# A graph network kernel whose edge sort is built up in another order

## The chip, the cores and the metric

The kernel runs on one core of a Trainium2 chip. The time is device microseconds from start to end, the median of three runs. A NeuronCore has five engines with instruction streams of their own, each in order: TensorE (PE in the rows, its weight loads PEld), VectorE (DVE), ScalarE (ACT), GpSimd (POOL) and SyncE (SP), which here only issues transfers. A name with a q at its end (SPq, POOLq) is the issuing side of an engine. Transfers run on 16 DMA engines beside them. Semaphores tie the streams together.

## The reference

Six layers of message passing over 5000 nodes with 128 features and 165 000 edges that come sorted by destination, and a layer norm at the end:

```python
C = 0.5 * (cos(edge_weight * PI / 10) + 1) * (edge_weight <= 10) * (edge_weight >= 0)
for l in range(6):
    W = (ssp(edge_attr @ mlp_w1[l] + mlp_b1[l]) @ mlp_w2[l] + mlp_b2[l]) * C[:, None]
    msg = (h @ conv_w1[l])[src] * W
    agg = segment_sum(msg, dst, 5000)
    h = h + ssp(agg @ conv_w2[l] + conv_b2[l]) @ lin_w[l] + lin_b[l]
return layernorm(x + h)
```

`ssp(x)` is softplus(x) minus log 2. All data is float32.

## The kernel before

**Units and windows.** The edges are worked on in 323 units of 512 edges (four tiles of 128). 23 units in a row are a period or window; there are 14. In every layer the source rows of a unit must be fetched. For 13 of the 23 units GpSimd gathers them from DRAM ("near" units). The edges of the first ten units of a window are sorted once, ahead of the layers, by the block of 125 source nodes that they read, into 10 sorted units of 512 slots and one spill unit. TensorE can then fetch source rows by a product with a 0/1 matrix (`pick`). The layers read what the sort left in DRAM: `slot_attr` (turned edge attributes), `slot_pick`, `slot_hots` (who adds to which node, times the cutoff), `near_hot` (the same for near units).

**The preparation** is what the change touches. Its stages in the program before:

1. SP loads weights, the destination, length and source lists, and a row of window bases (L513 to L523). DVE clears a tile `zeros`, makes constants and waits for all five list loads with one semaphore (`loads`).
2. The x product: for ten groups of 500 nodes, PE multiplies x by the first layer's weight, ACT copies the result (`xf_now`, L773), and it is split into three bf16 parts `xf_parts` by ACT and DVE in turns (L775, L916, L778, L919); ACT stores it to `xf_rows` for the gathers (L776). At its end SP copies x into `h_dram` and clears the slots of two windows (`slot_rows<-zeros`, L537).
3. DVE turns lists into floats, finishes the cutoff (L937 to L941) and the relative destinations (`dst_rel`, L943), and ranks the edges of window 0: `rank` (L958 to L964), `rank_pairs` (L968 to L982), `rank_slots` (L986 to L1008). PE sums over partitions between these steps (`sums`, `spills`).
4. The main stage follows a hand-made list `prep_order`, which all engines walk in the same order. Its beats are the 140 sorted units. In a beat the list has a load of attributes (`load`, SP, L549) for the unit three ahead; `rec` (PE turns the attributes, ACT copies them beside their metadata into one of four `rec` buffers, L793 and L795); and GpSimd scatters the 4 x 128 records to their slots in DRAM (L728), each by the slot numbers of the ranks. Two beats after a window's last unit the reading back of its 11 slot units begins: `back` (SP loads the slots, L561; the first of a window waits until all of the window's scatters have landed, and first clears the slots of the window after next), `post` (PE turns them into the one bank `p_xg`, ACT copies them to one of three `turned` buffers, L802; DVE makes `hots_new`, L1025), `pick` (PE spreads the row of slot sources over 125 partitions into the bank `p_win` with a float32 product, L1339; DVE compares, L1037), and `store` (SP stores all three, L568 to L574). Between them `hot` and `hot_store` make `near_hot` for one near unit at a time (L1044, L1051, L577). The ranks of the next window come at beats 0, 2, 3, 5 and 6 of each window.
5. After the list DVE clears `agg_t`, and computes the checks that choose between the usual path and a slow one (L1059 to L1092). Then all engines enter the layers.

The layer loop is the same in both programs, down to each engine's instructions.

## Time and profile before

| what | value |
|---|---|
| median of 3 runs | 7415.53 us (7407.91 to 7422.37) |
| the profiled execution's own time | 7406.89 us |
| its span, first to last instruction | 7405.1 us |
| from the start to the first scatter | 119.15 us |
| from there to the end of the last scatter | 927 us |
| from there to the first load of the layers | 77 us |
| the layers and the layer norm | 6282 us |
| busy share of the span: PE, DVE, ACT, POOL | 89%, 71%, 58%, 71% |

The busy shares are those of the whole span, and it has two very different parts. In the first 1123 us the PE row of the page's 40 slices reads 1 to 6 tenths; behind that it reads 9. The change is all in the first part, so that part has to be read by itself, by stretches.

### The profile page before, as it was taken

The numbers are of one execution on the slowest core, as the hardware profiler recorded it, in microseconds if no ns is written. First come the engines' busy times: TensorE is split into PE (matmuls) and PEld (weight loads), VectorE is DVE, ScalarE is ACT, GpSimd is POOL, SyncE is SP. The second block draws the span as 40 slices with busy tenths as digits, with TensorE's granted clock in tenths as the row PEclk, the third lists the DMA queues.
The fourth block names the chain that finished last, engine by engine and source line by source line (L and its number), as shares of the span: only waits on it lengthen the run. The fifth ranks groups of instructions, "written<-read, shape, count | busy, mean of one in ns | idle before, by whom it ended". The sixth has DMA issues, their size and how long they took to land. (4 is left out here: it accounts for less than half of the span.)

```text
span 7405.1 us, 213633 instructions
## 1 busy us (share of the span) xinstructions
PE 6622.7 (89%) x75173; PEld 5057.9 (68%) x75173; DVE 5225.2 (71%) x9359; ACT 4316.0 (58%) x6862; POOL 5233.7 (71%) x5297
## 2 busy tenths in 40 slices
PE   1555668999999999989999999999899999899997
PEld 1222226777767777767777777777677777677775
DVE  5777756777767777767777677777677777677776
ACT  1111116666656666656666666666566666566665
POOL 2665637777767777767777677777677777677774
PEclk9999999999999999999999999999999999999998
DMA  5777777777767777767777677777677777677776
GB/s 134 234 253 251 247 229 203 212 212 211 210 187 212 207 211 214 210 182 211 211 208 211 190 209 207 211 211 210 184 212 211 210 211 205 187 208 212 212 206 184
DMA packets 1063848, 1543.98 MB, mean 209 GB/s; under 512 B 257356, under 2 KB 602176, under 8 KB 1058888
## 3 DMA queue, kind: packets, MB, share of 16 engines
q1 hardware_dynamic: 858226, 1172.17, 51.2%
q0 software_dynamic: 169216, 340.01, 19.1%
q10 hardware_dynamic: 35350, 17.92, 0.9%
q8 instruction: 637, 10.44, 0.6%
q14 instruction: 419, 3.43, 0.1%
HBM read 1316.58 MB, written 215.52 MB: 207 GB/s over the span
## 5 line engine op out<-in xcount | busy, mean ns | idle before, releaser
L745 POOL DMA_INDIRECT xg<-xf_rows,src_all x4392 | 4314.8, 982 | 1540.0 <-issue 1389.9
L1361 PEld LDWEIGHTS p_w<-w_sb,ssp 128*128 128x128 f32 x16176 | 2133.4, 192 | 978.5 <-issue 876.5
L809 ACT ACTIVATE x_act<-p_lin 128x512 f32<-128x512 f32 x2024 | 1206.4, 596 | 1745.5 <-PE p_lin L1352 1730.5
L1352 PE MATMUL p_lin<-attr_sb,w_sb 101*128 101x512 f32 x4048 | 2169.7, 617 | 58.0 <-DVE ssp L1107 26.1
L1361 PE MATMUL p_w<-w_sb,ssp 128*128 128x128 f32 x16176 | 2141.5, 275 | 0.0
L1098 DVE TENSOR_TENSOR w_edge<-p_w,b_all 128x512 f32<-128x512 f32 x2022 | 1391.9, 688 | 643.0 <-PE p_w L1361 569.7
L813 ACT ACTIVATE x_act<-x_act,half_col 128x512 f32<-128x512 f32 x2024 | 1461.1, 722 | 65.7
L1107 DVE SCALAR_TENSOR_TENSOR ssp<-p_lin,x_act 128x512 f32<-128x512 f32 x2023 | 1387.6, 686 | 22.9 <-ACT x_act L813 19.5
L811 ACT ACTIVATE x_act<-x_act 128x512 f32<-128x512 f32 x2024 | 1276.3, 631 | 64.1
L1397 PE MATMUL p_win<-slot_hot,msg 128*128 128x168 f32 x7392 | 1213.8, 307 | 41.9 <-DVE msg L1121 39.5
L1397 PEld LDWEIGHTS p_win<-slot_hot,msg 128*128 128x128 f32 x7392 | 1074.5, 191 | 45.8 <-issue 43.3
L1121 DVE TENSOR_TENSOR msg<-w_edge,xg 128x512 f32<-128x512 f32 x1182 | 819.8, 694 | 255.4 <-DMA xg<-xf_rows,src_all 69.7
L728 POOL DMA_INDIRECT slot_rows<-rec,slot_no x560 | 585.4, 1045 | 457.7 <-ACT rec L795 294.9
L1121 DVE TENSOR_TENSOR msg<-w_edge,p_xg 128x512 f32<-128x512 f32 x840 | 578.2, 688 | 332.6 <-PE p_xg L1371 314.5
L1352 PEld LDWEIGHTS p_lin<-attr_sb,w_sb 101*128 101x128 f32 x4048 | 645.8, 191 | 150.4 <-issue 82.8
L1371 PE MATMUL p_xg<-xf_parts,pick 125*128 125x128 bf16 x10080 | 715.2, 221 | 2.2 <-DVE xf_parts L1172 2.0
L1371 PEld LDWEIGHTS p_xg<-xf_parts,pick 125*128 125x128 bf16 x10080 | 579.1, 98 | 39.2 <-issue 2.9
L1386 PE MATMUL p_near<-onehot,msg 128*32 128x32 f32 x35136 | 504.3, 199 | 69.7 <-DVE agg_t L1133 51.6
L1386 PEld LDWEIGHTS p_near<-onehot,msg 128*32 128x32 f32 x35136 | 384.2, 112 | 205.4 <-issue 51.6
L1133 DVE TENSOR_TENSOR agg_t<-p_near,agg_t 128x32 f32 x1098 | 211.1, 192 | 322.8 <-issue 315.9
L1332 PE MATMUL p_xg<-ident,back 128*104 128x128 f32 x616 | 164.2, 422 | 270.8 <-DMA back<-slot_rows 270.6
L745 POOL DMA_INDIRECT xg<-xf_rows,spill_src x336 | 331.1, 985 | 102.4 <-issue 100.9
(141 smaller groups left out, 2543.1 us busy)
## 6 DMA issues: line engine op xcount, KB each, us to landing
slot_hot<-slot_hots SPq DMA_DIRECT2D x928, 336.0 KB
attr_sb<-attr_t SPq DMA_DIRECT2D x1241, 200.0 KB
attr_sb<-slot_attr SPq DMA_DIRECT2D x927, 200.0 KB
pick<-slot_pick SPq DMA_DIRECT2D x844, 125.0 KB
onehot<-near_hot SPq DMA_DIRECT2D x1102, 64.0 KB
xg<-xf_rows,src_all POOLq DMA_INDIRECT x4392
slot_hots<-hots_new SPq DMA_DIRECT2D x154, 336.0 KB, 6.5
slot_rows<-zeros SPq DMA_DIRECT2D x28, 1144.0 KB, 10.7
```

The source lines that it names most:

```text
L745: nc.gpsimd.indirect_dma_start(out=xg[g % XG_BUFS][:, t * P:(t + 1) * P], out_offset=None, in_=xf_rows[p], in_offset=bass.IndirectOffsetOn ...
L809: nc.scalar.activation(x_act[s][:, :], p_lin[s][:, :], ACT.Abs).then_inc(abs_done, 1)
L811: nc.scalar.activation(x_act[s][:, :], x_act[s][:, :], ACT.Exp, scale=-1.0).then_inc(exp_done, 1)
L813: nc.scalar.activation(x_act[s][:, :], x_act[s][:, :], ACT.Ln, bias=half_col[:, :], scale=0.5).then_inc(ln_done, 1)
L1098: nc.vector.tensor_tensor(w_edge[turn(p, u)][:, :].rearrange("p (t f) -> p t f", f=P), p_w[turn(p, u)][:, :].rearrange("p (t f) -> p t f", ...
L1107: nc.vector.scalar_tensor_tensor(out=ssp[s][:, :], in0=p_lin[s][:, :], scalar=0.0, in1=x_act[s][:, :], op0=ALU.max, op1=ALU.add).then_inc( ...
L1121: nc.vector.tensor_tensor(msg[turn(p, u)][:, :], w_edge[turn(p, u)][:, :], x[:, :], ALU.mult).then_inc(msg_done, 1)
L1352: nc.tensor.matmul(p_lin[s][:, :], w1[w], attr_sb[j][0:lin_rows, :], start=True, stop=True).then_inc(lin_done, 1)
L1361: mm = nc.tensor.matmul(p_w[s][:, cols], ssp[s][:, cols], w2[p], start=True, stop=True)
L1371: mm = nc.tensor.matmul(p_xg[:, t * P:(t + 1) * P], pick[b % G_BUFS][0:BLOCK, t * TILE:(t + 1) * TILE], xf_parts[p][0:BLOCK, steps[u][2] * ...
L1386: mm = nc.tensor.matmul(p_near[f:f + STRIP, 0:NEAR], msg[s][:, t * TILE + f:t * TILE + f + STRIP], onehot[a % HOT_BUFS][:, t, :], start=(t ...
L1397: mm = nc.tensor.matmul(p_win[:, 0:SPAN], msg[s][:, t * TILE:(t + 1) * TILE], slot_hot[j][:, t, :], start=(u == first_of[w] and t == 0), s ...
```

## The change

Everything that changes is in the preparation; what is computed stays the same.

- **Start.** SP loads the source list first, then destinations and lengths; each load has a semaphore of its own, and `base_no` is copied from `bases` and not loaded. The clearing of `zeros` (now half as wide, stored in four pieces) and of the rows of ones goes from DVE to GpSimd. DVE starts on the ranks of window 0 as soon as the source list is in; the cutoff follows behind `rank_spilled`.
- **x product.** Its ten groups become items of `prep_order`, one group in six beats, with the bank `p_node`. The copy of x into `h_dram` is an item at beat 85.
- **Checks.** The checks and the clearing of `agg_t` are items at beats 8, 18, 28, 38 and 48; the last part comes at beats 90 and 95.
- **Loads.** The attribute loads of the sort are issued by ACT, from the other hardware queue.
- **Ranks.** `rank`, `rank_pairs` and `rank_slots` are cut into six pieces at beats 0, 1, 2, 3, 4 and 5. The sum over tiles is two bf16 additions and a reduce over ten tiles; the offsets are multiplied in bf16.
- **Read-back.** It begins one beat later (three beats behind the window). The clearing of the next window's slots is an item of its own at beat 2. `post` has two banks, `pick` two banks; the spread is a bf16 product of a row that ACT copies for it (`lo_row`); `slot_hots` is stored one beat earlier than the other two.
- **near_hot** is made and stored in runs of up to seven units.

```diff
-            for g in range(groups):
-                if g >= 2:
-                    sp.wait_ge(xf_product, g - 1)
-                sp.dma_start(h_in[g % 2][:, :], x_t[:, group_cols(g)]).then_inc(xt_loaded[g % 2], 16)
-            sp.dma_start(h_dram, x_t).then_inc(h_begun, 16)
...
-        prep_order = [("load", n) for n in range(LOAD_BUFS - 1)]
-        prep_order += [(what, 0) for what in ("rank", "sums", "pairs", "spills", "slots")]
-        beats = -(-len(sort_units) * slot_units // SORTED) + 2 * SORTED
-        for n in range(beats):
+        of_rank = (("rank", 0), ("pairs", 1), ("sums", 1), ("ranks", 2), ("spilled", 3), ("spills", 4), ("spill_ranks", 4), ("slots", 5))
+        prep_order = []
+        for n in range(max(-(-len(sort_units) * slot_units // SORTED) + 2 * SORTED, 96)):
             w, i = divmod(n, SORTED)
             if n < len(sort_units):
-                if w + 1 < wins:
-                    for what, when in (("rank", 0), ("sums", 2), ("pairs", 3), ("spills", 5), ("slots", 6)):
-                        if i == when:
-                            prep_order.append((what, w + 1))
+                prep_order += [(what, w + 1) for what, when in of_rank if i == when and w + 1 < wins]
                 if n + LOAD_BUFS - 1 < len(sort_units):
                     prep_order.append(("load", n + LOAD_BUFS - 1))
+                if i == 2 and w + 1 < wins:
+                    prep_order.append(("zero", w + 1))
                 prep_order.append(("rec", n))
+            for k, what in enumerate(("x", "proj", "high", "rest", "mid", "low")):
+                g, phase = divmod(n - k - 3, 6)
+                if phase == 0 and 0 <= g < groups:
+                    prep_order.append((what, g))
+            if n % 10 == 8 and n // 10 < 5:
+                prep_order.append(("check", n // 10))
+            if n == 85:
+                prep_order.append(("h", 0))
...
                 if what == "back":
                     w, i = slot_list[n]
                     if i == 0:
                         for j in range(REC_BUFS):
                             sp.wait_ge(rec_out[j], recs_out((w + 1) * SORTED, j))
-                        if w + 2 < wins:
-                            zero_slots(w + 2)
...
+            def load_rec(n):
+                w, i = sort_units[n]
+                if n >= LOAD_BUFS:
+                    act.wait_ge(rec_turned, n - LOAD_BUFS + 1)
+                act.dma_start(attr_sb[n % LOAD_BUFS][0:attrs, :], half_of(w * PERIOD + i)
+                              ).then_inc(rec_loaded[n % LOAD_BUFS], 16)
...
-                    nc.scalar.copy(turned[n % TURNED_BUFS][0:REC, :], p_xg[0:REC, :]).then_inc(turned_copied, 1)
+                    nc.scalar.copy(lo_row[n % TURNED_BUFS][:, :], p_back[n % 2][LO:LO + 1, :])
+                    nc.scalar.copy(turned[n % TURNED_BUFS][0:REC, :], p_back[n % 2][0:REC, :]).then_inc(turned_copied, 1)
...
-                stepped(nc.vector.tensor_reduce(block_sum[:, :], in_block[:, :, :].rearrange("p t b -> p b t"), AX.X, ALU.add))
-                stepped(nc.vector.tensor_copy(block_sum_b[:, :], block_sum[:, :]))
+                half, part = wt // 2, wt // 4
+                stepped(nc.vector.tensor_tensor(pairs[:, 0:half, :], in_block[:, 0:half, :], in_block[:, half:wt, :], ALU.add))
+                stepped(nc.vector.tensor_tensor(pairs[:, half:half + part, :], pairs[:, 0:part, :], pairs[:, part:half, :], ALU.add))
...
+            rank(0)
+            rank_pairs(0)
+            rank_ranks(0)
+            rank_spilled(0)
+            cutoff()
+            rank_spill_ranks(0)
+            rank_slots(0)
...
-                    if n >= 1:
-                        pe.wait_ge(turned_copied, n)
+                    if n >= 2:
+                        pe.wait_ge(turned_copied, n - 1)
...
-                    nc.tensor.matmul(p_win[0:BLOCK, :], ones_row[:, 0:BLOCK], turned[n % TURNED_BUFS][0:1, :],
+                    nc.tensor.matmul(p_lin[b % 2][0:BLOCK, :], ones_b[0:1, 0:BLOCK], lo_row[n % TURNED_BUFS][:, :],
```

VectorE at the start, before: from the last group of the x product to the first rank.

```order
L919 TENSOR_TENSOR xf_parts<-xf_rest,xf_parts 125x4x128
L925 CAST dst_f<-dst_sb 128x1296
L926 COPY bases<-dst_f 1x323
L928 COPY bases<-dst_f 1x10 x14
L932 CAST src_f<-src_all 128x560
L937 TENSOR_TENSOR cut<-angle 128x1296
L938 TENSOR_SCALAR angle<-cut_tmp 128x1296
L939 TENSOR_TENSOR cut<-cut,angle 128x1296
L940 TENSOR_SCALAR angle<-cut_tmp 128x1296
L941 TENSOR_TENSOR cut<-cut,angle 128x1296
L943 TENSOR_TENSOR dst_rel<-dst_f,p_node 128x1292
L958 TENSOR_TENSOR at_least<-src_f,edge_no 128x1640
```

VectorE at the start, in the changed program: right behind the constants.

```order
L953 CAST dst_f<-angle 128x1296
L955 TENSOR_SCALAR cut<-cut_tmp 128x1296
L957 COPY bases<-dst_f 1x323
L959 COPY bases<-dst_f 1x14x10
L963 CAST base_no<-bases 1x323
L965 CAST src_f<-src_all 128x560
L993 TENSOR_TENSOR at_least<-src_f,edge_no 128x1640
L996 TENSOR_TENSOR in_block<-at_least 128x1600
L999 TENSOR_TENSOR pairs<-in_block 128x800
L1000 TENSOR_TENSOR pairs<-pairs 128x400
L1002 TENSOR_REDUCE block_sum_b<-pairs 128x40
```

The 20 instructions of the x product are no longer ahead of the ranks, and the cutoff has gone behind the first eleven of them.

SyncE where one window's read-back ends and the next begins, before (`near_hot` is stored unit by unit, the zeros lie directly ahead of a `back`).

```order
L574 DMA slot_pick<-pick_new2 125x512
L577 DMA near_hot<-hot_new3 128x128
L549 DMA attr_sb3<-attr_t 100x512
L537 DMA slot_rows<-zeros 128x2288 x2
L561 DMA back1<-slot_rows 128x4x104
L568 DMA slot_hots<-hots_new1 128x672
L570 DMA slot_attr<-turned1 100x512
L574 DMA slot_pick<-pick_new0 125x512
L561 DMA back2<-slot_rows 128x4x104
```

SyncE at the same place in the changed program; the first `back` of the new window is the last row.

```order
L595 DMA slot_attr<-turned0 100x512
L599 DMA slot_pick<-pick_new0 125x512
L563 DMA slot_rows<-zeros 128x1144 x4
L585 DMA back1<-slot_rows 128x4x104
L590 DMA slot_hots<-hots_new2 128x672
L595 DMA slot_attr<-turned1 100x512
L599 DMA slot_pick<-pick_new1 125x512
L585 DMA back2<-slot_rows 128x4x104
```

The zeros have moved ahead of the last `back` of the old window, one beat earlier, and the attribute loads are gone from this queue.

ScalarE in two beats of the main stage, before.

```order
L793 COPY rec3<-meta 128x4x4
L795 COPY rec3<-p_w1 128x4x100
L802 COPY turned0<-p_xg 104x512
L793 COPY rec0<-meta 128x4x4
L795 COPY rec0<-p_w0 128x4x100
L802 COPY turned1<-p_xg 104x512
```

ScalarE in two beats of the changed program.

```order
L804 DMA attr_sb0<-attr_t 100x512
L823 COPY rec1<-meta 128x4x4
L825 COPY rec1<-p_w1 128x4x100
L841 COPY xf_now0<-p_node 125x512
L843 CAST xf_parts0<-xf_now0 125x4x128
L844 DMA xf_rows0<-xf_now0 125x4x128
L832 CAST lo_row2<-p_win 1x512
L833 COPY turned2<-p_win 104x512
L804 DMA attr_sb1<-attr_t 100x512
```

Each beat has gained a load and a one-row copy, and some beats the pieces of an x group.

## Rows read from the trace of the kernel before

**Rows 1.** Busy time by stage: PE, PEld, DVE, ACT, POOL, PEclk, DMA share, GB/s.

```profile
119.10:1046.30 927.20, 513.76 (x1405) 247.34 (x1405) 654.79 (x1441) 162.75 (x415) 585.35 (x560) 1.00 0.75 237
1046.30:1123.00 76.70, 41.16 (x83) 15.80 (x83) 41.24 (x102) 8.19 (x14) 0.00 (x0) 1.00 0.62 181
1123.00:7405.10 6282.10, 6044.76 (x73592) 4775.17 (x73592) 4471.88 (x7728) 4120.73 (x6394) 4645.90 (x4728) 0.98 0.72 206
```

**Rows 2.** Timeline of GpSimd: first scatters of windows 0, 2 and 13.

```profile
119.15 1.40 POOL L728 DMA_INDIRECT slot_rows<-rec,slot_no  x1 [116.00 <-ACT rec L795]
...
229.62 1.66 POOL L728 DMA_INDIRECT slot_rows<-rec,slot_no  x1 [0.30 <-issue]
...
988.25 0.96 POOL L728 DMA_INDIRECT slot_rows<-rec,slot_no  x1 [0.30 <-issue]
```

**Rows 3.** Groups by line, 119 to 1110 us: busy, mean ns, idle before and its releaser.

```profile
L728 POOL DMA_INDIRECT slot_rows<-rec,slot_no x560 | 585.4, 1045 | 457.7 <-ACT rec L795 294.9 <-issue 162.9
...
L963 DVE TENSOR_REDUCE block_sum<-in_block 128x40 f32<-128x1600 bf16 x13 | 43.6, 3355 | 0.5
```

**Rows 4.** Waits by releaser, 119 to 1110 us: total, times, longest.

```profile
ACT turned L802 <- DMA slot_attr<-turned: 451.4, 125, 13.8
...
POOL slot_rows L728 <- ACT rec L795: 294.9, 46, 116.0
```

**Rows 5.** Timeline of one handover from window to window: start, duration, engine, idle before.

```profile
720.35 0.94 SPq L537 DMA_DIRECT2D slot_rows<-zeros  x2
...
736.95 0.58 ACT L802 COPY turned<-p_xg 104x512 f32<-104x512 f32 x1 [13.75 <-DMA slot_attr<-turned]
...
738.82 0.96 POOL L728 DMA_INDIRECT slot_rows<-rec,slot_no  x1 [13.17 <-ACT rec L795]
```

**Rows 6.** Timeline of the rank burst that follows, same columns.

```profile
738.15 1.77 DVE L968 TENSOR_REDUCE block_no<-at_least 128x40 f32<-128x1560 bf16 x1
...
752.14 2.06 PE L1339 MATMUL p_win<-turned,ones_row 1*125 1x512 f32 x2 [6.80 <-DVE pick_new L1037]
...
756.44 1.05 POOL L728 DMA_INDIRECT slot_rows<-rec,slot_no  x1 [5.05 <-ACT rec L795]
```

**Rows 7.** ScalarE timeline: first and last of eight copies in a smooth stretch.

```profile
821.87 0.49 ACT L795 COPY rec<-p_w 128x400 f32<-128x400 f32 x1 [9.47 <-PE p_w L1324]
...
857.38 0.49 ACT L795 COPY rec<-p_w 128x400 f32<-128x400 f32 x1 [3.86 <-PE p_w L1324]
```

**Rows 8.** Short stretches, columns as in rows 1.

```profile
12.00:14.00 2.00, 0.00 (x0) 0.00 (x0) 0.00 (x0) 0.00 (x0) 0.00 (x0) 1.00 1.87 54
66.00:68.00 2.00, 0.00 (x0) 0.00 (x0) 0.00 (x0) 0.00 (x0) 0.00 (x0) 1.00 1.00 420
75.00:76.00 1.00, 0.00 (x0) 0.00 (x0) 0.00 (x0) 0.00 (x0) 0.00 (x0) 1.00 0.34 125
372.54:439.50 66.96, 38.62 (x104) 18.49 (x105) 50.24 (x111) 11.87 (x31) 42.64 (x40) 1.00 0.81 257
```

**Rows 9.** VectorE timeline at the start: cutoff, first rank, last copy of the metadata.

```profile
85.86 1.51 DVE L937 TENSOR_TENSOR cut<-angle 128x1296 f32<-128x1296 f32 x1
...
93.76 1.87 DVE L958 TENSOR_TENSOR at_least<-src_f,edge_no 128x1640 bf16<-128x1640 f32 x1
...
117.35 0.20 DVE L1008 COPY meta<-src_f 128x40 f32<-128x40 f32 x1
```

**Rows 10.** Timeline of the tail: first and last read-back, clearing, first layer load.

```profile
1053.76 0.89 SPq L561 DMA_DIRECT2D back<-slot_rows  x1
...
1092.69 0.81 SPq L561 DMA_DIRECT2D back<-slot_rows  x1
...
1105.27 4.46 DVE L1059 MEMSET agg_t<- 128x5288 f32 x1 [1.05 <-issue]
...
1123.09 0.31 SPq L587 DMA_DIRECT2D attr_sb<-slot_attr  x1
```

**Rows 11.** Part 6 of the page: one kind of store, size, issue to landing.

```profile
slot_hots<-hots_new SPq DMA_DIRECT2D x154, 336.0 KB, 6.5
```

More of the change, by code:

```diff
@@ L316, in gnn_resnorm @@
         hots_made = sem("hots_made")
-        hots_out = [sem(f"hots_out{j}") for j in range(BACK_BUFS)]
+        hots_out = [sem(f"hots_out{j}") for j in range(HOTS_BUFS)]
         hot_out = [sem(f"hot_out{j}") for j in range(NEW_BUFS)]
@@ L475, in gnn_resnorm @@
         posts = range(len(slot_list))
-        hots = range(len(near_steps))
+        hot_chunks = []
+        for a in range(len(near_steps)):
+            h = steps[near_steps[a]][1]
+            if hot_chunks and hot_chunks[-1][1] + hot_chunks[-1][2] == h and hot_chunks[-1][2] < HOT_CHUNK:
+                hot_chunks[-1][2] += 1
+            else:
+                hot_chunks.append([a, h, 1])
+        hots = range(len(hot_chunks))
         post_at, hot_at = 0, 0
-        prep_order = [("load", n) for n in range(LOAD_BUFS - 1)]
@@ L494, in gnn_resnorm @@
-                for what, q in (("back", post_at), ("post", post_at - 1), ("pick", post_at - 2), ("store", post_at - 3)):
+                    min(post_at, len(posts) - 1) // slot_units * SORTED + SORTED + 3
+                    + min(post_at, len(posts) - 1) % slot_units * SORTED // slot_units <= n or n >= len(sort_units) + 3):
+                for what, q in (("back", post_at), ("post", post_at - 1), ("hots", post_at - 1), ("pick", post_at - 2),
+                                ("hots_store", post_at - 2), ("store", post_at - 3)):
@@ L497, in gnn_resnorm @@
                 post_at += 1
-            while hot_at < len(hots) + 2 and hot_at * len(sort_units) // len(hots) <= n:
-                for what, q in (("hot", hot_at), ("hot_store", hot_at - 2)):
+            while hot_at < len(hots) + 1 and hot_at * len(sort_units) // len(hots) <= n:
+                for what, q in (("hot", hot_at), ("hot_store", hot_at - 1)):
                     if q in hots:
@@ L502, in gnn_resnorm @@
                 hot_at += 1
-        for what, those in (("load", sort_units), ("rec", sort_units), ("back", posts), ("post", posts), ("pick", posts),
-                            ("store", posts), ("hot", hots), ("hot_store", hots), ("slots", range(wins))):
-            assert [q for kind, q in prep_order if kind == what] == list(range(len(those)))
+        for what, those in (("rec", len(sort_units)), ("back", len(posts)), ("post", len(posts)), ("pick", len(posts)),
+                            ("store", len(posts)), ("hots_store", len(posts)), ("hot", len(hots)), ("hot_store", len(hots)),
+                            ("low", groups), ("h", 1), ("late", 1), ("check", 5)):
+            assert [q for kind, q in prep_order if kind == what] == list(range(those)), what
         def picks_before(q):
@@ L563, in _ @@
                                  ).then_inc(back_loaded[n % BACK_BUFS], 16)
+                if what == "hots_store":
+                    sp.wait_ge(hots_made, n + 1)
+                    sp.dma_start(slot_hots[n], hots_new[n % HOTS_BUFS][:, :, :].rearrange("p t c -> p (t c)")
+                                 ).then_inc(hots_out[n % HOTS_BUFS], 16)
                 if what == "store":
@@ L719, in _ @@
             numbers(earlier_f[:, :, :], [[1, wt], [-1, wt]], 0)
+            pool.wait_ge(consts, 5)
+            for a in attr_sb:
+                nc.gpsimd.memset(a[96:P, :], 1.0).then_inc(ones_ready, 1)
+            pool.wait_ge(ones_ready, ATTR_BUFS)
+            nc.gpsimd.memset(zeros[:, :], 0.0).then_inc(zeros_ready, 1)
             for n, (w, i) in enumerate(sort_units):
                 if i == 0:
-                    wait_alone(pool, "pool", slots_zeroed[w % 2], 32 * (w // 2 + 1))
+                    wait_alone(pool, "pool", slots_zeroed[w % 2], 16 * ZERO_PARTS * (w // 2 + 1))
                     wait_alone(pool, "pool", slots_known, w + 1)
@@ L895, in _ @@
             dve.sem_inc(h_stored, 16 * groups)
-            stepped(nc.vector.memset(zeros[:, :], 0.0))
-            dve.sem_inc(zeros_ready, 1)
-            for a in attr_sb:
-                stepped(nc.vector.memset(a[96:P, :], 1.0))
             stepped(nc.vector.memset(half_pi[:, :], PI / 2))
```

334 lines of the change are left out of this document (192 added, 142 removed).

## The prediction

> **What bounds the kernel now.** I read the busy time by stage first. The last 6282 us (layers and norm) are not touched by the change: the time can only move in the 1123 us ahead of them [rows 1]. In these, I looked at GpSimd, the only engine that scatters: the first scatter is at 119.15 us, windows 2 to 12 take (988.25 - 229.62) / 11 = 69.0 us each, the first two 55.2, the last one 58.0 [rows 1, 2]. Forty scatters at 1.045 us with 0.30 us of issue between them [rows 2, 3] would need 53.8 us. So the first windows run at GpSimd's pace, and a later window loses 15 us. The waits say to whom: GpSimd waits 294.9 us for ACT's `rec`, of which 116 are the start [rows 4], so 179 us in 13 windows.
>
> The timeline of a window shows two losses. At the handover SP issues 2.3 MB of zeros in front of the first read-back; ACT then waits 13.75 us for the landing of a `slot_attr` store behind them, its next `rec` comes late, and GpSimd stands for 13.17 us [rows 5]. Some 10 us later the ranks hold DVE from 738.15 for over 11 us; PE's spread of the next `pick` waits 6.80 us for DVE, and GpSimd again 5.05 us [rows 6]. The rest of a window is smooth: eight `rec` copies from 821.87 to 857.38 us, 5.07 us a beat, GpSimd's own pace [rows 7].
>
> The third candidate is DMA. In a typical window its share is 0.81 [rows 8], that is 54 of 67 us. A window moved faster than this has little room.
>
> **The change, part by part.** I work against the profiled execution (7406.9 us; its span is 7405.1), which is 8.6 us below the median of the runs.
>
> *Start.* The source list is 0.66 MB in runs of 32 bytes and trickles at 54 GB/s [rows 8]: 12.3 us. Started at about 2 us it is in at 14.5; the two other lists, 1.3 MB at 420 GB/s [rows 8], are in 3.2 us later, with some 2 us to land: DVE starts at 20 us, and has 3.5 us of conversions. From the first rank operation to the last metadata copy it took 117.55 - 93.76 = 23.8 us [rows 9]. Of this the reduce of 3.36 us [rows 3] becomes two additions and a reduce of a quarter, about 1.9 us, and a cast goes: 22.2 us remain. The cutoff, 93.76 - 85.86 = 7.9 us [rows 9], now lies inside. 20 + 3.5 + 22.2 + 7.9 = 53.6, and 1.6 us from there to the first scatter as before: **some 54 us for 119, a gain of 65 us**. Clearing on GpSimd and the zeros of two windows (4.7 MB, 11 us at 420 GB/s) are done well before 54 us. Bounds: 50 us if the lists overlap, 70 us if weights and biases on the same queue come in between.
>
> *Windows.* Ten smooth beats are 50.7 us [rows 7]. The eleventh slot unit costs one step of the read-back alone, (1092.69 - 1053.76) / 10 = 3.9 us [rows 10]. The zeros need 2.3 MB / 420 GB/s = 5.6 us [rows 8]; they go one beat earlier but through the same 16 engines. The x product moves into the windows: ten stores of 0.26 MB, for which the row at 75 us shows 125 GB/s, 2.1 us each; ten loads, 2.6 MB; the copy of x, 2.6 MB in and out. That is 21 + 6 + 12 = 39 us in 11 windows, 3.5 a window, of which I let half hide. Sum 50.7 + 3.9 + 5.6 + 1.8 = **62 us for 69.0**. What goes is the rank stall (the longest piece is now 4.8 us, and four `rec` buffers hold 20 us of scatters) and the part of the handover that is ordering and not volume. Next late is DMA. DVE gets two operations for an x group every six beats and the checks in pieces of under 6 us (the clearing of 4.46 us [rows 10] in two halves); against this stand 1.6 us less for ranks a window and `near_hot` in fewer instructions. The cover is the same four buffers. PE's bf16 spread saves about 1.8 us of 2.06 a unit, but PE is not what is waited for. ACT gets per beat a load issue and a copy of 0.6 us; it is a fifth busy in this stage [rows 1], so I cost them at nothing as long as the loads, which are three beats (15 us) ahead, land in time.
> Bounds: 54.5 us (GpSimd alone, 53.8 and a little) and 69 us (nothing won). I take 62, nearer to the DMA sum, since DMA at 0.81 of 67 us is 54 us already. The first two windows stay at 55, the last, which has neither zeros nor ranks, at 58. 11 x 7.0 gives **77 us**.
>
> *Tail.* From the last scatter to the first load of the layers 76.7 us pass [rows 1, 10]. The clearing and checks start at 1105.27 and the layers at 1123.09 [rows 10]: 17.8 us, all moved away. But the last stores, issued in the first microseconds of this stretch, must still land, 6.5 us in the median for `slot_hots` [rows 11], before the flag: 8 us are won. Beginning the read-back a beat later costs nothing here, since it is the landing of the last scatters that starts it. The second banks and the earlier `slot_hots` store loosen its loop: 4 us of 77. **12 us.** Bounds 5 and 22.
>
> *Layers.* Same instructions: 0, with the spread of the runs.
>
> Sum: 65 + 77 + 12 = 154 us. 7406.9 - 154 = 7253 against the profile, 7415.5 - 154 = 7261.5 against the median. I name **7260 us**. With 58 to 67 us a window and the bounds of start and tail, the forecast's own range is 7205 to 7325.
>
> **The rivals.**
>
> *A, some DMA engines are full already.* At 75 us only the last stores of `xf_rows`, of 125 partitions, are under way, and the share stands at 0.34, as if five or six of 16 engines worked [rows 8]. Should `slot_pick` (125 partitions) and the attribute transfers (100 partitions) also load only a part of the engines, then these engines have more than the mean share of 0.81 and may be at their limit; a window then cannot shrink. 68 us a window, 4 us lost on the moved x stores: 65 + 11 x 1 - 4 + 12 = 84, or 7415.5 - 84 = 7331. Against it: within a window there are stretches at 5.07 us a beat, and DMA runs low when DVE holds the rest up. For it: the share at 75 us, and 3.9 us for a read-back step whose 0.89 MB would take 2.1 us at 420 GB/s.
> The Trainium skill, DMA: Bandwidth & Descriptors, on why a DMA increments its semaphore by 16, says that a transfer is split over the largest number of engines up to 16 that divides its outer dimension, always the lowest-numbered. That would be 5 engines for 125 and 10 for 100; the share of 0.34 agrees with 5. By it the lowest five engines carry about 1.3 times the mean of a window's bytes and stand at 1.0 when the mean is 0.8, and the time is that of rival A.
>
> *B, GpSimd alone bounds.* All stalls go, and the volume hides: 54.5 us a window, and the tail at its better bound. 65 + 11 x 14.5 + 22 = 247: 7169 us. For it: the smooth stretches run at exactly GpSimd's pace. Against it: DMA would have to be at a share of over 0.99 for 11 windows on end, where the best window shows 0.81.
>
> *C, slower: the loads behind ACT's wait.* ACT waits for `slot_attr` landings in 125 of 154 beats, 3.6 us each, up to 13.8 [rows 4]. The attribute loads now stand behind this wait, and x copies and a third transfer source are added. If a load comes over 15 us late, PE's turn, ACT's `rec` and GpSimd wait in every beat, and each late `rec` makes the next stores late. The start and the tail give 77 us; C decides from 69.0 + 77 / 11 = 76 us a window. At 80 us the time is 7415.5 - 77 + 121 = 7460. Against it: landings would have to double from their 6.5 us [rows 11].
>
> *D, the start does not move.* If the first scatter still waits for something else (weights, biases, zeros) until 85 us: 7260 + 31 = 7291, inside the range.
>
> **How the numbers follow.** Forecast 0.55 (with D inside it), A 0.24, B 0.13, C 0.05, 0.03 for time between A and no change. No change is what one measurement of this kernel cannot tell from zero, 0.2% or 15 us: 7401 to 7430. All but C and a sliver lie below: faster 0.93, same 0.02, slower 0.05. For 8 in 10 the range takes in A at 7331 and leaves out half of B and all of C: **7180 to 7335**.
>
> **What would show it.** First scatter at 50 to 60 us, and the last metadata copy of window 0 just before it. Scatters of windows 2 to 12 spaced 60 to 64 us; GpSimd's wait for `rec` down from 179 to under 80 us, its longest under 8 us; no DVE rank burst over 5 us. DMA share of a window up from 0.81 to about 0.9: if it stays at 0.8 while windows stay at 67 or more, A was right; if GpSimd has only 0.30 us gaps, B. DVE without the clearing at the end, the layers' first load 65 us behind the last scatter. The stretch of the layers must come out at 6282 us within 10; if not, the prediction is wrong in what it left out. It is also wrong if ACT's loads show `rec` waiting for `attr_sb`, or if the start is later than 70 us.

## The result: the start is won, the windows are not

| | before | changed kernel |
|---|---|---|
| median of the runs (4 each) | 7418.95 us | 7362.35 us |
| lowest to highest | 7407.91 to 7423.84 us | 7358.45 to 7365.75 us |
| ratio, 95% interval | | 0.9927 [0.9913, 0.9941] |
| profiled execution, its span | 7406.9, 7405.1 us | 7363.66, 7361.9 us |

The change gains 0.7%, 57 us, where 154 us were forecast; 7362 us lies above the range of 7180 to 7335 us. The direction was right. The stages of the changed kernel, cut as [rows 1] are (first scatter, end of the last one, first load of the layers); the last line is one window in the middle. Columns: busy time and instructions of TensorE, its weight loads, VectorE, ScalarE and GpSimd, then granted clock, DMA share, GB/s.

```profile
55.28:999.90 944.62, 359.90 (x1359) 222.20 (x1360) 602.57 (x1189) 233.30 (x585) 585.40 (x560) 0.52 0.80 240
999.90:1072.60 72.70, 24.57 (x74) 12.49 (x74) 28.76 (x79) 15.79 (x30) 0.17 (x1) 0.50 0.72 198
1072.60:7361.90 6289.30, 6051.64 (x73592) 4780.85 (x73592) 4468.72 (x7728) 4123.01 (x6394) 4646.37 (x4728) 0.98 0.72 206
594.46:666.99 72.53, 26.26 (x98) 15.33 (x97) 46.02 (x92) 16.48 (x42) 41.78 (x40) 0.50 0.86 270
```

The first scatters of windows 0, 2 and 13, as [rows 2] (start, duration, idle before):

```profile
55.28 1.42 POOL L760 DMA_INDIRECT slot_rows<-rec,slot_no  x1 [47.02 <-ACT rec L825]
...
170.26 0.96 POOL L760 DMA_INDIRECT slot_rows<-rec,slot_no  x1 [0.31 <-issue]
...
939.00 0.96 POOL L760 DMA_INDIRECT slot_rows<-rec,slot_no  x1 [1.63 <-ACT rec L825]
```

From these, the 43.2 us between the two spans:

| stage | before | after | gained |
|---|---|---|---|
| to the first scatter | 119.1 | 55.3 | 63.8 |
| windows 0 and 1 | 110.5 | 115.0 | -4.5 |
| windows 2 to 12 | 758.6 (69.0 each) | 768.7 (69.9 each) | -10.1 |
| window 13 | 58.0 | 60.9 | -2.9 |
| last scatter to layers | 76.7 | 72.7 | 4.0 |
| layers | 6282.1 | 6289.3 | -7.2 |

So the start did all the work. The windows did not shrink by 7 us each; they grew by one. The growth lies where the moved work lies, as far as one execution of each kernel can say: windows 0 to 6, which now hold the items of the x product, took 470.0 us for 455.0, window 8 with the copy of x 72.5 for 69.2, and windows 9 to 12, with neither, 68.0 each for 69.4. What failed to come is the saving. Who waited in windows 2 to 12 of the changed kernel (total, times, longest):

```profile
ACT lo_row L832 <- DMA slot_attr<-turned: 549.5, 114, 13.5
DVE hots_new L1125 <- DMA back<-slot_rows: 216.5, 70, 7.9
POOL slot_rows L760 <- ACT rec L825: 184.2, 54, 14.9
```

ScalarE waited 451.4 us for the same landings in all windows before [rows 4]; now 549.5 us in eleven. The transfers of the same stretch, by size and median time to landing:

```profile
slot_hots<-hots_new SPq DMA_DIRECT2D x120, 336.0 KB, 9.3
back<-slot_rows SPq DMA_DIRECT2D x120, 208.0 KB, 9.4
...
slot_rows<-zeros SPq DMA_DIRECT2D x41, 572.0 KB, 7.4
```

`slot_hots` landed in 6.5 us before [rows 11]. The stall of [rows 5] is still there, and still at the handover. The next fence is from window 7, which begins at 525.28 us: the zeros of the next window are issued from 534.37 us on, and ScalarE's long wait begins when their issue ends.

```profile
534.37 7.05 SPq L563 DMA_DIRECT2D slot_rows<-zeros  x4
...
553.94 0.57 ACT L832 CAST lo_row<-p_win 1x512 bf16<-1x512 f32 x1 [11.79 <-DMA slot_attr<-turned]
...
558.56 0.57 ACT L832 CAST lo_row<-p_xg 1x512 bf16<-1x512 f32 x1 [3.57 <-DMA slot_attr<-turned]
...
559.63 0.48 ACT L825 COPY rec<-p_w 128x400 f32<-128x400 f32 x1
...
560.90 0.96 POOL L760 DMA_INDIRECT slot_rows<-rec,slot_no  x1 [13.22 <-ACT rec L825]
```

ScalarE waits 11.79 us for a `slot_attr` store, then 3.57 for the next; only then comes `rec`, and GpSimd has stood 13.22 us. The zeros go one beat earlier than before, and the landing behind them is as late as before. A mean DMA share of 0.86 with slow transfers of every kind fits what the prediction's rival A describes, that some engines are full and the others are not; these rows alone do not show it, the experiments do.

### The profile page after: what moved, and what is told of

Its sections match the earlier page's. It is cut to its first block and busy times, and to the rows that moved or that the text cites. A ratio compares the mean times of both kernels' runs of the same rounds, so it can differ in the third digit from the quotient of the medians.

```text
span 7361.9 us, 212613 instructions
## 1 busy us (share of the span) xinstructions
PE 6438.8 (87%) x75033; PEld 5016.8 (68%) x75033; DVE 5135.6 (70%) x9045; ACT 4376.7 (59%) x7015; POOL 5239.4 (71%) x5304
## 5 line engine op out<-in xcount | busy, mean ns | idle before, releaser
L1483 PE MATMUL p_win<-slot_hot,msg 128*128 128x168 f32 x7392 | 1217.2, 308 | 44.6 <-DVE msg L1198 43.2
L1125 DVE TENSOR_SCALAR hots_new<-node_no,back 128x168 f32<-128x168 f32 x616 | 193.1, 375 | 288.6 <-DMA back<-slot_rows 282.7
```

Source lines behind the costliest of these rows:

```text
L1483: mm = nc.tensor.matmul(p_win[:, 0:SPAN], msg[s][:, t * TILE:(t + 1) * TILE], slot_hot[j][:, t, :], start=(u == first_of[w] and t == 0), s ...
```

## The experiments

All times are medians of four runs (two for `e6_pick127` and `e7_pick126`); before was run beside them in every group, with medians of 7424.0 (e1 to e4), 7417.1 (e5 to e8), 7421.9 (e9 to e12), 7412.2 (e13 to e16) and 7419.6 us (e17, e18). Window length is (last scatter - first scatter) / 14 of the profiled execution; before 66.2, the changed kernel 67.4 us.

| kernel | time | ratio to before, interval | window |
|---|---|---|---|
| changed kernel | 7362.4 | 0.9927 [0.9913, 0.9941] | 67.4 |
| e1_both | 7156.9 | 0.9644 [0.9628, 0.9660] | 54.7 |
| e2_pick128 | 7197.7 | 0.9702 [0.9685, 0.9718] | 57.6 |
| e3_attr96 | 7267.9 | 0.9788 [0.9771, 0.9804] | 61.8 |
| e4_f32spread | 7360.8 | 0.9915 [0.9899, 0.9932] | 67.4 |
| e5_before_both | 7332.4 | 0.9881 [0.9863, 0.9900] | 62.5 |
| e6_pick127 | 7822.7 | 1.0543 [1.0518, 1.0569] | 95.8 |
| e7_pick126 | 7242.0 | 0.9761 [0.9734, 0.9787] | 60.6 |
| e8_layers | 7153.9 | 0.9644 [0.9626, 0.9662] | 54.6 |
| e9_both_burst | 7145.2 | 0.9631 [0.9615, 0.9647] | 53.8 |
| e10_after_burst | 7364.6 | 0.9916 [0.9897, 0.9936] | 67.7 |
| e11_both_zeros_late | 7159.4 | 0.9646 [0.9630, 0.9662] | 55.2 |
| e12_both_loads_sp | 7168.4 | 0.9655 [0.9639, 0.9671] | 55.9 |
| e13_both_onebank | 7151.0 | 0.9650 [0.9632, 0.9668] | 54.6 |
| e14_both_onebank_burst | 7142.5 | 0.9636 [0.9619, 0.9652] | 54.3 |
| e15_both_old_order | 7168.9 | 0.9669 [0.9652, 0.9687] | 55.8 |
| e16_both_older | 7219.1 | 0.9742 [0.9725, 0.9759] | 59.2 |
| e17_older_small_hot | 7198.8 | 0.9699 [0.9682, 0.9715] | 57.7 |
| e18_older_beat2 | 7168.6 | 0.9659 [0.9643, 0.9675] | 56.4 |

### Do a few DMA engines set the windows? (e1 to e4)

`e2_pick128` stores `slot_pick` with 128 rows instead of 125 (3 more rows of data; the layers read 125 as before):

```diff
-    slot_pick = nc.dram_tensor("slot_pick", [wins * slot_units, BLOCK, UNIT], BF16, kind="Internal").ap()
+    slot_pick = nc.dram_tensor("slot_pick", [wins * slot_units, P, UNIT], BF16, kind="Internal").ap()
...
-                        sp.dma_start(slot_pick[n], pick_new[b % PICK_BUFS][0:BLOCK, :]).then_inc(pick_out[b % PICK_BUFS], 16)
+                        sp.dma_start(slot_pick[n], pick_new[b % PICK_BUFS][:, :]).then_inc(pick_out[b % PICK_BUFS], 16)
```

`e3_attr96` stores `slot_attr` and loads the sort's attributes as 96 and 4 rows instead of 100:

```diff
-                    sp.dma_start(slot_attr[n], turned[n % TURNED_BUFS][META:REC, :]).then_inc(attr_out[n % TURNED_BUFS], 16)
+                    for rows in (slice(0, 96), slice(96, attrs)):
+                        sp.dma_start(slot_attr[n, rows, :], turned[n % TURNED_BUFS][META + rows.start:META + rows.stop, :]
+                                     ).then_inc(attr_out[n % TURNED_BUFS], 16)
```

`e1_both` does both. `e4_f32spread` leaves transfers alone and spreads the pick in float32 again, without `lo_row`.

> The changed kernel, with the transfers of the sort laid out otherwise and the same bytes but 1%: slot_pick is stored with 128 partitions instead of 125, and the slot_attr stores and the attribute loads of the sort go as 96 rows and 4 rows instead of 100. Theory L (a few DMA engines carry the 125- and 100-row transfers and are full at a mean share of 0.8): windows 2 to 12 fall from 69.9 us to about 58, the wait of ACT for slot_attr from 632 us to under 400, the time by 110 to 140 us, to about 7240. Rival O (order and landing time of the stores: SP issues in order, three turned buffers): the layout changes nothing, and the six more issues a window make it the same or a few us slower: 7355 to 7385. Rival P (TensorE at 0.50 of its clock in this stage): no change either, 7360.

> The changed kernel with slot_pick alone stored with 128 partitions instead of 125; everything else as it is. Theory L: the fullest engines lose about an eighth of their work: windows 2 to 12 at 60 to 63 us, the time down by 75 to 110 us, to about 7270. Rivals O and P: within 10 us of the changed kernel, 7360.

> The changed kernel with the slot_attr stores and the attribute loads of the sort as 96 + 4 rows instead of 100; slot_pick stays at 125. Theory L: the fullest engines lose about a ninth of their work, so windows 2 to 12 at 61 to 64 us and 60 to 95 us less, about 7285; less than with both changed. Rivals O and P: 7355 to 7385.

> The changed kernel with the float32 spread of before (the product reads the first row of turned, no bf16 row copy on ACT). The granted clock in the sort should go back from 0.50 towards 1.00 if the longer products keep TensorE busier. Rival P (the halved clock holds the sort back): 20 us or more faster. Theory L and rival O: TensorE is not waited for, the time stays within 10 us of 7362; windows 2 to 12 at 69 to 71 us.

Measured against the changed kernel: e1 -205 us, e2 -165, e3 -94, e4 -2 (e4's interval overlaps that of the changed kernel). The full-engine theory stands, and it underrated the gains: -122, -92 and -77 were expected. Both edits move the same bytes; e2 even moves more. They do not add (259 against 205), since together they run into the next limit. Windows 2 to 12 of the kernel before, of the changed kernel and of e1, each from its own trace:

```profile
229.62:988.25 758.63, 435.69 (x1178) 207.76 (x1177) 551.72 (x1211) 135.17 (x341) 464.18 (x440) 1.00 0.78 248
...
170.26:939.00 768.74, 295.73 (x1099) 179.16 (x1098) 489.17 (x989) 191.29 (x477) 456.06 (x441) 0.50 0.83 248
...
169.47:771.46 601.99, 292.54 (x1119) 174.99 (x1119) 496.25 (x1006) 200.36 (x485) 466.99 (x440) 0.50 0.99 319
```

and, in e1, the same transfers and waits as shown above for the changed kernel:

```profile
slot_hots<-hots_new SPq DMA_DIRECT2D x121, 336.0 KB, 5.4
back<-slot_rows SPq DMA_DIRECT2D x121, 208.0 KB, 5.3
```

```profile
ACT lo_row L835 <- DMA slot_attr<-turned: 179.5, 76, 7.9
POOL slot_rows L762 <- issue: 126.8, 413, 1.2
...
POOL slot_rows L762 <- ACT rec L828: 8.2, 27, 0.3
```

The share goes from 0.83 to 0.99 and the rate from 248 to 319 GB/s. `slot_hots` and `back`, which were not touched, land in 5.4 and 5.3 us for 9.3 and 9.4. GpSimd's wait for `rec` falls from 184.2 to 8.2 us. All that is left is its own pace. In e4 the time did not move, though the clock did: TensorE's granted clock was 1.00 in windows 2 to 4, where the changed kernel had 0.52, and they took 201.7 us for 208.1; windows 5 to 12, at 0.50 in the changed kernel and from 388 us on in e4 too, took 569.0 us for 560.6. So neither the clock nor the extra row copy has a cost that can be told from zero.

### Is it the number of rows? (e6, e7)

The same kernel as e2, with 127 or 126 rows stored in place of 128:

```diff
-                        sp.dma_start(slot_pick[n], pick_new[b % PICK_BUFS][:, :]).then_inc(pick_out[b % PICK_BUFS], 16)
+                        sp.dma_start(slot_pick[n], pick_new[b % PICK_BUFS][0:127, :]).then_inc(pick_out[b % PICK_BUFS], 16)
```

> The changed kernel with slot_pick stored as 127 rows instead of 125. Theory L with the rule that the number of rows sets the number of engines (the largest divisor up to 16): 127 has none but 1, so one engine carries each of these 127 KB transfers. At 420 GB/s over 16 engines one engine needs 5.0 us for it; ten of them are 50 us a window on top of that engine's share of the rest, about 50 us: windows of about 100 us, DMA share near 0.55, time 7360 + 12 x 31 = 7730 (7550 to 7950). If the rows merely cost by their bytes, or if only rows that do not fill the partitions in a regular way are slow, it is the changed kernel's 7362 within 15 us. If more rows are simply better, it is that of e2_pick128, 7198.

> The changed kernel with slot_pick stored as 126 rows. Theory L with the rule of divisors: 14 engines, nearly as good as 16: 7200 (7185 to 7235), slot_hots landing at 7 us. A rival for which only the full 128 partitions help: 7362 within 15 us. One row more than in the changed kernel should then change nothing.

Two rows more than the changed kernel cost it 460 us; one row more gains 120. A stretch of some eleven windows of e6, and its transfers:

```profile
200.00:1300.00 1100.00, 282.82 (x1079) 168.19 (x1079) 481.93 (x970) 185.63 (x465) 422.73 (x421) 0.50 0.54 169
```

```profile
back<-slot_rows SPq DMA_DIRECT2D x117, 208.0 KB, 12.2
```

Everything waits for transfers, and the mean share is 0.54. Windows 2 to 12 take 103.8 us each (95.8 is the mean of all 14), near the 100 expected from one engine at 1/16 of 420 GB/s [rows 8]. No cost by bytes can do this; a count of engines that divides the rows can: 127 has 1, 126 has 14, 125 has 5, 128 has 16. In e3 too, 100 rows (10) against 96 (16), more engines gained. e7 came out 7 us above its range: 14 engines are nearly, not quite, as good as 16 (60.6 against 57.6 us a window).

The Trainium skill, DMA: Bandwidth & Descriptors, on why a DMA increments its semaphore by 16, states this rule and gives 127 partitions as its example for 1 engine; the windows of 103.8 us agree. That these are always the lowest-numbered engines, as the page also has it, no row here shows. It can only be argued: e2 and e3 each gain alone, and if 125-row and 100-row transfers went to different engines, relieving the less full of them would have brought nothing.

The sum for the fullest engine, which the prediction did not make, can be made from the rows; what follows is an estimate. A full engine moves 319 GB/s / 16 / 0.99 = 20.1 GB/s, as e1's windows show. A window of the changed kernel moves 248 GB/s for 69.9 us, 17.3 MB: 1.4 MB of it in transfers of 125 rows (`slot_pick`, `xf_rows`), 4.2 MB in those of 100 rows, 11.7 MB in others. If these use 5, 10 and 16 engines, and the five are among the ten, the fullest engine has 0.29 + 0.42 + 0.73 = 1.44 MB, which takes 71 us; measured are 69.9. The same sum gives 70 us for the kernel before (measured 69.0), 65 for e3 (63.0) and 63 for e7 (62.0). It is too high for e2 (63 for 58.4) and e6 (124 for 103.8), so one rate for all kinds of transfers is too coarse. By it the kernel before stood at this limit already.

### What the old order does with the same layouts (e5)

The edits of e1 on the kernel before:

```diff
-                    sp.dma_start(slot_attr[n], turned[n % TURNED_BUFS][META:REC, :]).then_inc(attr_out[n % TURNED_BUFS], 16)
+                    for rows in (slice(0, 96), slice(96, attrs)):
+                        sp.dma_start(slot_attr[n, rows, :], turned[n % TURNED_BUFS][META + rows.start:META + rows.stop, :]
+                                     ).then_inc(attr_out[n % TURNED_BUFS], 16)
```

> The kernel before, in its old order, with the two layouts of e1_both (slot_pick stored as 128 rows, the attribute transfers of the sort as 96 + 4 rows) and nothing of the change. Theory L (a few DMA engines are full in both kernels, and the change could not win more in a window than these let it): the old order gains too, but less than the changed one, because its stalls at the handover and at the rank burst are order and not volume. Windows 2 to 12 go from 69.0 to 62 to 65 us, the tail from 76.7 to about 55: 7424 - 11 x 5.5 - 20 = 7345 (7310 to 7375). Against e1_both (7157) that leaves about 190 us to the change, more than the 154 forecast. Rival H (all of the old stalls were DMA landings; the order was worth nothing but the start): windows of 56 us, 7424 - 143 - 25 = 7256, 65 to 100 us over e1_both. Rival O (the old order is bound by its own stalls): windows of 69 us, time within 15 us of 7424.

7332 us: 85 less than before, 175 more than e1. Windows 2 to 12 take 64.8 us each at a share of 0.83:

```profile
230.86:943.46 712.60, 430.33 (x1177) 210.50 (x1177) 549.84 (x1215) 135.52 (x342) 458.76 (x441) 0.50 0.83 264
```

Here the share is low because the order is in the way, as one window shows (its zeros are issued at 632.98 us, its ranks hold VectorE from 645.18 to 656.73 us); `back` lands in 3.8 us in the median, yet ScalarE waits behind the zeros, and then behind VectorE's ranks:

```profile
644.58 0.58 ACT L805 COPY turned<-p_xg 104x512 f32<-104x512 f32 x1 [9.56 <-DMA slot_attr<-turned]
...
646.45 0.95 POOL L731 DMA_INDIRECT slot_rows<-rec,slot_no  x1 [5.83 <-ACT rec L798]
...
659.16 2.07 PE L1342 MATMUL p_win<-turned,ones_row 1*128 1x512 f32 x2 [7.28 <-DVE pick_new L1040]
...
662.18 0.49 ACT L798 COPY rec<-p_w 128x400 f32<-128x400 f32 x1 [9.40 <-PE p_w L1327]
663.46 0.96 POOL L731 DMA_INDIRECT slot_rows<-rec,slot_no  x1 [5.05 <-ACT rec L798]
```

So the prediction's two stalls are real, 10.9 us of GpSimd's time in this window, and a gain from the change exists: 64.8 - 54.7 = 10.1 us a window between e5 and e1, and 59.6 - 42.3 = 17.3 us in the tail. Whether it comes from the parts that the prediction names is the next section's question. In the changed kernel it cannot be cashed, since its windows end with the full engines. The two causes hid each other: layout alone brings 4.2 us a window (69.0 to 64.8), the change alone, x product moved in, -0.9 (69.0 to 69.9), both 14.3.

### Which part of the order? (e9 to e18)

Each puts one part back. The ranks in a burst (e9 on e1, e10 on the changed kernel):

```diff
-        of_rank = (("rank", 0), ("pairs", 1), ("sums", 1), ("ranks", 2), ("spilled", 3), ("spills", 4), ("spill_ranks", 4), ("slots", 5))
+        of_rank = (("rank", 0), ("pairs", 3), ("sums", 3), ("ranks", 3), ("spilled", 3), ("spills", 5), ("spill_ranks", 5), ("slots", 6))
```

> e1_both with the rank steps of a window bunched again: pairs, sums, ranks and spills of beat 1 to 3 all at beat 3, the rest at beats 5 and 6, about as in the kernel before. Theory S (once no DMA engine is full, the losses of order come back as the bound): DVE is held for some 12 us in one piece, the next pick and the spill of its stores wait, and GpSimd loses 3 to 5 us a window: 7157 + 12 x 4 = 7205 (7180 to 7230). Rival H (four rec buffers and the three beats of lead hide it): within 15 us of 7157.

> The changed kernel itself with the same bunched ranks. Theory L: its windows of 69.9 us are set by the full engines, and the burst lies beside transfers that are under way anyway: 7362 within 15 us. If the burst costs here as much as in e9_both_burst, then DMA did not set the windows alone: 7362 + 12 x 4 = 7410.

The zeros a beat later (e11); the loads of the sort on SP's queue (e12):

```diff
-                if i == 2 and w + 1 < wins:
+                if i == 3 and w + 1 < wins:
```

> e1_both with the zeros of the next window one beat later, directly ahead of the first read-back in SP's queue, as in the kernel before. Theory S: the first read-back lands about 5 us later in each window, of which the buffers hide about half: 7157 + 13 x 2.5 = 7190 (7170 to 7215). Rival H: hidden, 7157 within 15 us.

> e1_both with the attribute loads of the sort back on SP's queue, ahead of the zeros and stores of each beat, as in the kernel before. Theory S: a load then stands behind SP's waits for read-back, copies and picks; TensorE's turn and ACT's rec come late at the handover, and windows lengthen by 2 to 5 us: 7157 + 12 x 3 = 7195 (7170 to 7230). Rival H: the three beats of lead hide it, 7157 within 15 us; or ACT, freed of 0.3 us an issue, makes it a little faster.

None costs what I expected. With the burst e9 is 12 us below e1, though the two intervals of the ratio touch each other over most of their length, so a gain is not shown; its windows 2 to 12 are (759.44 - 167.95) / 11 = 53.8 us, which is the 53.8 of forty scatters that the prediction worked out [rows 2, 3], at a full DMA share:

```profile
167.95:759.44 591.49, 290.07 (x1119) 173.23 (x1119) 494.84 (x1005) 201.93 (x487) 456.33 (x440) 0.51 1.00 325
```

e10 is within 2 us of the changed kernel, as theory L said; but since the burst costs nothing in e9 either, e10 no longer tells the two theories apart. e11 adds 2 us, e12 11 us, and their intervals too overlap that of e1.

The next row of kernels stacks the parts: one PSUM bank each for the turned read-back and the spread pick (e13), with the burst (e14), with zeros and loads as before (e15), and with the read-back a beat earlier, `slot_hots` stored with the other two and `near_hot` in single steps (e16). Of the last three, e17 is e15 with the `near_hot` pieces alone, e18 with the beat alone.

```diff
-        p_back = [p_xg, p_win]
+        p_back = [p_xg, p_xg]
...
-NEW_BUFS = 2
+NEW_BUFS = 4
...
-HOT_CHUNK = 7
+HOT_CHUNK = 1
```

> e1_both with one PSUM bank each for the turned read-back and for the spread pick, as before, instead of two. Theory B2 (the second banks uncouple TensorE from DVE and ACT and are what the other parts hide behind): alone, with ranks in short pieces, it costs 1 to 3 us a window: 7157 + 12 x 2 = 7181 (7160 to 7200). Rival N (banks do not matter): 7157 within 15 us.

> e13 with the bunched ranks of e9_both_burst. Theory B2: now DVE's long piece stops the pick, TensorE behind it, its turn of the next records, ACT's rec and GpSimd, some 5 us a window as in the kernel before: 7157 + 12 x 6 = 7230 (7200 to 7260). Rival N: within 15 us of 7145 (e9).

> e14 with the zeros directly ahead of the first read-back and the loads on SP's queue. Theory B2: the handover stall is back as well, 64 us a window: 7157 + 11 x 9 = 7256 (7230 to 7275), which leaves e5's later start of 63 us and little else to the other parts. If it stays under 7200, what the old order loses lies in the beat of the read-back, the order of the stores or the near_hot pieces, and e16 shows it.

> e15 with the read-back a beat earlier, slot_hots stored with the other two and near_hot in pieces of one step. Theory B2: nothing more, within 15 us of e15. Rival: this is where the old order's loss lies: 10 us a window over e1, 7157 + 110 = 7267, with e15 well below it. In either case it should come within 20 us of e5's 7332 less the start: 7269.

> e15 with near_hot made and stored in pieces of one step (126 of 64 KB) instead of up to seven. If SP's extra 108 issues and waits for DVE (36.1 us in e16) lie on the path: 7169 + 36 = 7205. If not, 7169 within 15 us, and I expect this, since SP waits only little and e16's largest new wait is DVE's for slot_hots landings, 111.9 us.

> e15 with the read-back one beat earlier, as in the kernel before. Now SP reaches the wait for a window's last scatters before they are done, with the next loads behind it: 2 us a window, 7169 + 25 = 7194 (7180 to 7215). If it stays at 7169 and e17 too, the slot_hots store at the end of a step is what is left for e16's 50 us.

The theory of the second banks fell: e13 and e14 are not slower than e1. All four named parts together (e15) cost 12 us, with intervals that overlap (18 us by the ratios to before), and the beat nothing (e18). This is the answer on the prediction's parts: with the rank burst and the zeros put back as well, windows 2 to 12 take 56.3 us for 54.7, so in this kernel they bring back 1.6 of the 10.1 us that e5 loses. `near_hot` in small pieces (183 stores, not the 126 of the expectations, for 28) costs 30 us (e17), which I had not expected. e16 loses another 20. It is left for the later `slot_hots` store, which no kernel here has alone; for it speaks VectorE's wait, which e15, e17 and e18 do not have, 98.9 us over windows 2 to 12.

```profile
DVE hots_new L1128 <- DMA slot_hots<-hots_new: 98.9, 50, 6.5
```

In the small form VectorE needs two operations a step, 79.4 us for 137 steps; in the form of the changed kernel, in that kernel's own trace, it is 34.6 us for 17 pieces of six or seven steps, 0.31 us a step for 0.58. The two groups of e17, over 170 to 800 us:

```profile
L1153 DVE TENSOR_TENSOR hot_new<-earlier_f,cut 128x128 f32<-128x128 f32 x137 | 40.3, 294 | 14.3
L1147 DVE TENSOR_TENSOR earlier_f<-node_no,dst_rel 128x128 f32<-128x128 f32 x138 | 39.1, 283 | 1.1
```

That saving lies on an engine that is busy for 0.8 of a window in e1. Between e16 (7219) and e5 less the 64 us of the start (7269) another 50 us stay open. Some 13 of them lie in the tail (59.6 us in e5, 46.6 in e16), where e5 still has the clearing and the checks. The rest lies in the windows, 64.8 us for 60.6: the shorter rank code (`block_sum` by a reduce of 3.35 us is gone), four parts of zeros for two, or the spread from bf16. No kernel here tells them apart.

### The layers, and the best version (e8)

e1 with the layers' `pick` loaded as 128 rows and their attributes as 96 + 4:

```diff
-                sp.dma_start(attr_sb[j][0:attrs, :], rows).then_inc(attr_loaded[j], 16)
+                for some in (slice(0, 96), slice(96, attrs)):
+                    sp.dma_start(attr_sb[j][some, :], rows[some, :]).then_inc(attr_loaded[j], 16)
```

> e1_both, and in the layers pick loaded as 128 rows and the attributes as 96 + 4 rows. Theory L for the layers: their mean DMA share is 0.7 and the lowest engines may stand at 0.9, but TensorE is at 0.95 and more there and waits for loads hardly at all: 7157 within 15 us, layers 6290 within 10. Rival: gathers (xg) share the same engines and land late now and then; balanced loads bring 20 to 60 us.

7153.9 against 7156.9 us: nothing, although more than half of the layers' loads (2028 attributes and 844 picks of 4902) have 100 or 125 rows in e1. There, in e1, TensorE is busy for 6058 of 6292 us and waits for DMA for about 31 us in all. The same layout is worth 205 us in one stage and nothing that shows in the next. The fastest kernels are e14 and e9, 3.6 to 3.7% below before, with intervals that overlap that of e1.

## Why the prediction was wrong, point by point

- **What bounds the kernel.** Partly right. GpSimd's waits were read rightly, and so were the two stalls; e5 shows them with the engines relieved. That the rank burst and the place of the zeros are what makes them long was not borne out: with both put back, e15 stays at 56.3 us a window. And "In a typical window its share is 0.81 [rows 8], that is 54 of 67 us" took the mean of 16 engines for the limit. With 125 and 100 rows the windows took 69.0 us before and 69.9 in the changed kernel, at means of 0.78 and 0.83; with 128 and 96 + 4 they went to 54.7 at 0.99.
- **Start.** Right: 54 forecast, 55.3 measured, 63.8 us gained for 65. The sum of lists, ranks and cutoff held.
- **Windows.** The failed step: 62 forecast, 69.9 measured, 77 us expected and -10 found (with the other three windows -17.5). The sum "50.7 + 3.9 + 5.6 + 1.8" takes the ten smooth beats at GpSimd's pace and adds only what the handover and the x product bring. The DMA work of the beats themselves stands in it at nothing, since by the mean share it fits. It does not fit on the engines that carry the 125- and 100-row transfers: these need about 70 us, by the estimate above, and with their work spread (e1) windows take 54.7. The prediction's own row of 125 GB/s for a 125-row store [rows 8] pointed to this and was used for `xf_rows` only, not for `slot_pick`, which has the same rows and fourteen times the count. The bound of 69 ("nothing won") was passed by 0.9 us. The term for the x product held: 1.8 a window is 20 us in all, and 15.0 + 3.4 us more were measured in the windows that hold it.
- **Tail.** 12 forecast, 4.0 measured. The clearing and checks are gone as said; but the read-back loop has the same full engines, and the flag waits for the last `slot_attr`:

```profile
1071.42 0.14 DVE L1169 TENSOR_REDUCE far_flag<-far_parts 1x1 int32<-1x3 f32 x1 [7.07 <-DMA slot_attr<-turned]
```

With e1's layouts this wait is 3.52 us and the tail 42.3 us. So its size was a DMA time too, and the 8 and 4 us that the prediction took off had no room. With the engines relieved there is room: between e5 and e1 the tail loses 17.3 us.
- **Layers.** 0 forecast, 7.2 us longer, inside the 10 allowed. The experiments lie at 6278.3 (e18) to 6298.2 us (e3), and e5, which runs the old kernel's layers but for the row layouts, at 6289.5, so the change is not its likely cause; what is stays open.
- **Rival A** was right in its mechanism and 31 us short (7331 for 7362). Against the profiled executions it is 41: windows 24.5, tail 8.0, layers 7.2, start 1.2. It was given 0.24, less than half of the forecast. What spoke against it, smooth stretches at 5.07 us a beat, was no evidence: engines that are full over a window of 69 us can still be ahead of GpSimd for 35 us, while the buffers take up what is late. **Rival B** (54.5 us a window) did not come true in the changed kernel. With the row layouts it did, 54.7 us in e1 and 53.8 in e9, at the DMA share of 0.99 and 1.00 that the prediction held against it. **C** did not come: ScalarE's waits for `slot_attr` grew, from 451.4 us to 549.5 in eleven windows alone, but windows stayed at a mean of 69.9 us, short of the 76 from which it decides, and TensorE waited for an attribute load of the sort only once, for 2.2 us. **D** did not come.
- **What would show it.** The test written down, on the DMA share of a window, was "if it stays at 0.8 while windows stay at 67 or more, A was right". That is what the profile showed, and the experiments bore it out.

## What to carry to other kernels

Before adding up bytes, write beside every transfer how many rows it has and how many engines that gives; then sum the time of the fullest engine, not the mean. A mean DMA share of 0.8 with landings that lengthen is a full resource, and a layout with 96 or 128 rows can be what a reordering waits for. In windows and tail the new order brought -13.5 us by itself and 126 us behind the layout; the layout brought 85 us in the whole kernel by itself and 205 behind the new order. Where two limits lie this close together, undoing one shows little of the other: relieve the one (e1), and only then test the order (e5, e16).

## What was not expected of the hardware

One row in a store changes everything: 125, 126, 127 and 128 rows give 67.4, 60.6, 95.8 and 57.6 us a window, 7362, 7242, 7823 and 7198 us in all.

TensorE's granted clock fell in the sort from 1.00 [rows 1] to 0.50 (1.2 GHz), in the changed kernel and in e5, where TensorE runs the instructions of before in their order. It fell between 75 and 85 us in the changed kernel, where TensorE was busy for 2.9 of the 10 us, and at 388 us in e4, behind 10 us in which it was busy for 6.1, so these rows do not say why. The fence is the page's row of the clock (40 slices, tenths), of e5:

```profile
PEclk6555559999999999999999999999999999999998
```

It had no price that can be told from zero: two spreads of a pick take 2.07 us in e5 and 2.06 before [rows 6], and TensorE's busy time in windows 2 to 12 is 430.3 us for 435.7. Among the changed kernel's own runs the one with a mean clock of 0.986 took 7358.45 us, the three with 0.918 to 0.919 took 7361.05 to 7365.75. The seven runs of before beside e1 to e4 had mean clocks of 0.911 to 0.986 and took 7413.85 to 7427.41 us, in no order with the clock. What moved it between executions of the same work is open.
